# Expert outputs of a mixture-of-experts layer: gathered per token at the end, or added per expert into the residual stream

## The chip, the cores and the metric

The kernel runs on one core of one Trainium2 chip. Five engines work side by side, each on its own list of instructions, and wait for each other by semaphores: TensorE (PE; its weight loads are listed as PEld), VectorE (DVE), ScalarE (ACT), GpSimd (POOL) and SyncE (SP). SyncE and GpSimd also issue DMA transfers, which 16 DMA engines carry out. The metric is the time of the program on the device in microseconds; the profile gives the span from the first to the last instruction of one profiled execution.

## The reference

One layer of a vision transformer over 8 images. Tokens are embedded, a class token is put in front (1025 tokens of 128 values for each image), and two attention layers follow. Then each token is sent to two of 64 experts:

```
T = B * S;  E = wr.shape[1];  C = CAP_FACTOR * (T * TOP_K // E)     # 8 * 1025, 64, 512
probs = softmax(x2 @ wr);  gate_v, gate_i = top_k(probs, 2)
gate_v = gate_v / sum(gate_v)
pos  = rank of the token among those of its expert;  keep = pos < C
buf[ef, pos] += x2 * keep                                          # slots, 512 for each expert
h = gelu(buf @ w1 + b1);  y = h @ w2 + b2                          # per expert: 128 -> 512 -> 128
ys = y[ef, pos] * (gate * keep)
return x + ys.reshape(T, 2, H).sum(axis=1)                         # x: residual stream after attention
```

There are 16,400 pairs of token and expert, and 32,768 slots: about half of the slots stay empty.

## The kernel before, in words

Everything is written out by hand: each engine has one function that lists its instructions in order, and a table `STEP` (line 50) says at which of the 64 steps of an attention turn each small piece of work stands. There is no scheduler; waits are on named semaphores.

The program has three parts.

1. Attention, 16 turns (8 images by 2 layers). Beside the attention of one turn the pieces of the next and the last are done. In seven of these turns, and once after the last, an image is routed: VectorE finds the two experts, the rank within each and the gates (`route`, lines 1018 to 1082: the pieces `routa`, `routb`, `routc` at steps 59, 60 and 61), and GpSimd's `scatter` (line 1323) sends the normalised tokens `x2` into DRAM, tensor `slots_in`, by 18 indirect transfers of 128 rows of 512 bytes. A slot of an expert stands at row expert x 512 + rank. The image's residual stream goes to DRAM, tensor `stream`, as nine tiles of 128 rows: the class token in row 0 of the first tile (127 rows of that tile hold nothing of use), the 1024 tokens in the other eight.

2. Experts, two in each round of a loop. SyncE loads the inputs of an expert (`xin`), its weights (`w1t`, `w2t`) and its bias (`b2t`). TensorE transposes the inputs (`turn_slots`), multiplies up (`up`) and down (`down`). VectorE takes the transposed inputs and splits them and the weights in two parts (`take_slots`), and takes the output of `down` with the bias added (`take_down`, into `yout`, of which there are two; their memory is `hb`). GpSimd stores `yout` in DRAM, tensor `slots_out` (line 1381), and at the end of a round waits for both stores before it frees the buffers (`ysf`). The inputs' memory is `N`, the weights' `nT` and `ctxT`, the biases' a part of `x2`. `take_down` of an expert waits until the store of the expert two before has landed.

   VectorE's order in a round is `take_slots(2g)`, `take_down(2g-1)`, `take_slots(2g+1)`, `take_down(2g)`; TensorE's is `turn_slots(2g)`, `down(2g-1)`, `turn_slots(2g+1)`, `up(2g)`, `up(2g+1)`, `down(2g)`.

3. The end, per image. SyncE loads the image's stream, GpSimd gathers the two rows of each token from `slots_out` by 18 indirect transfers (line 1397), VectorE multiplies each by its gate and adds it (lines 1220 and 1225), and SyncE stores the sum in the output. Indices and gates were kept in SBUF since the routing (`gidx`, `gate`).

Of the kernel before, what the change touches and what calls it, by code (L numbers as in the profile page):

```python
# [16 lines left out]
P = 128  # L17
D = 128
# [24 lines left out]
GRP = 3 * C  # L43

# [78 lines left out]
def build(nc, x, cls_tok, pe, tokW, wq1, wk1, wv1, bq1, bk1, bv1, wo1, bo1,  # L123
          ln1g, ln1b, wq2, wk2, wv2, wo2, ln2g, ln2b, wr, w1, b1, w2, b2,
          ident_d, headmask_d, headmaskT_d, lower_d, iota_d, valid_d, out):
    ctx = ExitStack()
    with ctx:
# [6 lines left out]
        def sem(name):  # L134
# [3 lines left out]
        slots_in = nc.dram_tensor("slots_in", [SLOTS, D], F32).ap()  # L138
        stream = nc.dram_tensor("stream", [B * NT * P, D], F32).ap()
        slots_out = nc.dram_tensor("slots_out", [SLOTS, D], F32).ap()  # L140
# [29 lines left out]
        gidx = sb("gidx", [P, B, NT, TOPK], U32)  # L170
        gate = sb("gate", [P, B, NT, TOPK])
# [39 lines left out]
        x2 = sb("x2", [P, NT, D])  # L211
# [16 lines left out]
        xin = [N[:, 0:4, :], N[:, 4:8, :]]  # L228
# [7 lines left out]
        rows = [N, G[:, 0], x2, nT]  # L236
        fin = [hb[:, 0], hb[:, 1], ctxT[:, :, :],
               oh[:, :, :, :].rearrange("p k c e -> p (k c e)").rearrange("p (c d) -> p c d", d=D)]
# [3 lines left out]
        gi = sb("gi", [P, 4, NT, TOPK], U32)  # L242
        gg = sb("gg", [P, 4, NT, TOPK])
# [14 lines left out]
            st ln lnlink biased hi qclink ohr ohp bd cm ce cmk ctx x2 gd ge rlink consts ohs runlink oh scat sidx gated rden x2g pcs normg normn x2f res resd0 resd1  # L258
            wa0 wa1 wb0 wb1 bb0 bb1 xi0 xi1 tp xt xh wh ws hp gl yp yo yst0 yst1 done
            tick gi ga0 ga1 rs0 rs1 rs2 rs3 fin stored out0 out1 out2 out3 ysf""".split()  # L260
# [3 lines left out]
        CONSTS = 26  # L264
# [37 lines left out]
        def _(sp):  # L302
# [7 lines left out]
                     (wrt[:, :], wr), (lower[:, :], lower_d), (b1t[:, :, :], b1)]  # L310
# [104 lines left out]
            sp.wait_ge(s["yst0"], 16 * (E // 2))  # L415
            sp.wait_ge(s["yst1"], 16 * (E // 2))

            def load_stream(b, i):
                sp.dma_start(fin[i], stream[bass.ds(b * NT * P, NT * P), :].rearrange("(c p) d -> p c d", p=P)
                             ).then_inc(s["rs%d" % i], 16)  # L420

            with sp.Fori(0, B // 4) as g:
                for m in range(4):
                    load_stream(4 * g + m, m)
                for m in range(4):
                    b = 4 * g + m
                    sp.wait_ge(s["fin"], b + 3)
                    sp.dma_start(out[bass.ds(b, 1), 1:S + 1, :].rearrange("o (c p) d -> p (o c) d", p=P),
                                 fin[m][:, 1:NT, :]).then_inc(s["out%d" % m], 16)
                    sp.dma_start(out[bass.ds(b, 1), 0, :], fin[m][0:1, 0, :]).then_inc(s["out%d" % m], 16)  # L430
                for m in range(4):
                    sp.wait_ge(s["out%d" % m], 32 * g + 32)
                    sp.sem_inc(s["stored"], 1)
# [3 lines left out]
        def _(pe_):  # L437
# [223 lines left out]
            def turn_slots(e, g, i):  # L661
# [3 lines left out]
                for c in range(SC):  # L665
                    mm = pe_.transpose(psX[:, c * P:(c + 1) * P], xin[i][:, c, :], ident[:, :])  # L666
# [200 lines left out]
        def _(dve):  # L867
            dve.sem_inc(s["p1u"], TAKEN_0)
            dve.memset(G[:, 0, 0:SC, :], 0.0)
# [148 lines left out]
            def route(z, name, link):  # L1018
# [31 lines left out]
                elif name == "routa":  # L1050
                    link(dve.tensor_scalar(keep[:, :, :], pk[:, :, :], float(CAP), None, ALU.is_lt))

                    for k in range(TOPK):
                        dve.tensor_tensor(rt[:, 2 + k, :], keep[:, k, :], valid[:, :], ALU.mult)
                        dve.scalar_tensor_tensor(rt[:, 4 + k, :], e1[:, k, :], float(CAP), pk[:, k, :], ALU.mult,
                                                 ALU.add)
                        ins = dve.tensor_scalar(rt[:, 6 + k, :], pk[:, k, :], float(CAP - 1), None, ALU.min)
                    link(ins)
                    for k in range(TOPK):
                        dve.tensor_scalar(rt[:, 8 + k, :], rt[:, 2 + k, :], -OUT_OF_BOUNDS, OUT_OF_BOUNDS - CAP,  # L1060
                                          ALU.mult, ALU.add)
                        ins = dve.scalar_tensor_tensor(rt[:, 10 + k, :], e1[:, k, :], float(CAP), rt[:, 6 + k, :],
                                                       ALU.mult, ALU.add)
                    link(ins)
                elif name == "routb":
                    dve.wait_ge(s["x2f"], b + 1)
                    for k in range(TOPK):
                        dve.tensor_tensor(sidx[:, :, k], rt[:, 4 + k, :], rt[:, 8 + k, :], ALU.add)
                        ins = dve.tensor_scalar(gidx[:, bass.ds(b, 1), :, k].rearrange("p o c -> p (o c)"),
                                                rt[:, 10 + k, :], -float(CAP), 0.0, ALU.add, ALU.max)  # L1070
                    ins.then_inc(s["sidx"], 1)
                elif name == "routc":
# [9 lines left out]
                    ins.then_inc(s["gated"], 1)  # L1082

# [89 lines left out]
            dve.sem_inc(s["ws"], 2)  # L1173

# [287 lines left out]
```

## Time and profile before

| what | value |
|---|---|
| median of 3 runs (lowest, highest) | 2855.58 us (2850.81, 2866.26) |
| the profiled execution | 2853.66 us |
| its span | 2851.9 us |
| attention, with the last image's routing | 0 to about 2178 us |
| experts | about 2178 to 2641 us |
| end: gathers, sums, stores | about 2641 to 2852 us |

How it is read: the busy time of an engine says where work lies, the time line says what an engine waited for. A time line row has the start in us, the duration in us, the engine, the line of the kernel, the operation, the tile written and the tiles read, and in brackets how long the engine stood idle before it and who ended that. An engine's name with a q (SPq, POOLq) stands for its sequencer, which issues transfers and computes addresses.

### The profile page before, as it was taken

The numbers are of one execution on the slowest core, as the hardware profiler recorded it, in microseconds if no ns is written. First come the engines' busy times: TensorE is split into PE (matmuls) and PEld (weight loads), VectorE is DVE, ScalarE is ACT, GpSimd is POOL, SyncE is SP. The second block draws the span as 40 slices with busy tenths as digits, with TensorE's granted clock in tenths as the row PEclk, the third lists the DMA queues.
The fourth block names the chain that finished last, engine by engine and source line by source line (L and its number), as shares of the span: only waits on it lengthen the run. The fifth ranks groups of instructions, "written<-read, shape, count | busy, mean of one in ns | idle before, by whom it ended". The sixth has DMA issues, their size and how long they took to land.

```text
span 2851.9 us, 59587 instructions
## 1 busy us (share of the span) xinstructions
PE 2325.0 (82%) x17992; PEld 1259.4 (44%) x17992; DVE 1900.2 (67%) x4529; ACT 1614.0 (57%) x3289; POOL 729.8 (26%) x1090
## 2 busy tenths in 40 slices
PE   3878999999899999989999998999944999999000
PEld 2323334344333434433343443333423999999000
DVE  2867888887888888787888878788732444444122
ACT  1357777667677766667776666777721444444000
POOL 1152010342401034240103334010243111111766
PEclk9999999999999999999999999999966999999555
DMA  1363202121120212112021211202002555554442
GB/s 36 66 168 86 36 13 49 32 42 37 31 36 13 49 27 40 32 33 35 14 48 25 40 32 30 35 13 43 14 14 75 156 156 156 157 157 141 100 99 66
DMA packets 142013, 173.47 MB, mean 61 GB/s; under 512 B 27831, under 2 KB 101058, under 8 KB 141744
## 3 DMA queue, kind: packets, MB, share of 16 engines
q1 hardware_dynamic: 122288, 122.76, 19.5%
q0 software_dynamic: 19456, 47.37, 6.2%
q8 instruction: 138, 2.26, 0.3%
q14 instruction: 131, 1.07, 0.1%
HBM read 71.26 MB, written 51.91 MB: 43 GB/s over the span
## 4 chain that ended last, share of the span: by engine, by line
PE 42%; issue 30%; POOL 11%; DVE 11%; ACT 3%; SPq 2%; DMA 1%; DVEq 0%; POOLq 0%; ACTq 0%
PE ps L455 10%; PE ps L684 8%; PE psV L482 7%; DVE mxu L890 4%; POOL slots_in L1330 3%; PE ps L674 3%; PE ps L675 2%; PE ps L676 2%; PE psX L516 2%; POOL G L1397 1%; SPq L338 1%; POOL N L1397 1%; POOL sm L1264 1%; PE psX L666 1%; ACT pr L818 1%
## 5 line engine op out<-in xcount | busy, mean ns | idle before, releaser
L890 DVE TENSOR_REDUCE mxu<-ps 128x1 f32<-128x512 f32 x2048 | 1335.3, 683 | 346.1 <-PE ps L455 334.2
L818 ACT ACTIVATE pr<-ps 128x512 f32<-128x512 f32 x2048 | 1114.7, 594 | 396.1 <-PE ps L472 374.6
L455 PE MATMUL ps<-kst,qst 64*128 64x512 f32 x2048 | 821.4, 477 | 30.8 <-DVE mxu L890 10.2
L472 PE MATMUL ps<-qst,kst 64*128 64x512 f32 x2048 | 823.7, 471 | 25.3 <-ACT pr L818 14.8
L482 PE MATMUL psV<-pr,vt 128*32 128x256 f32 x8192 | 682.5, 406 | 7.2 <-ACT avs L727 4.1
L455 PEld LDWEIGHTS ps<-kst,qst 64*128 64x128 f32 x2048 | 336.7, 194 | 378.4 <-DVE mxu L890 276.0
L472 PEld LDWEIGHTS ps<-qst,kst 64*128 64x128 f32 x2048 | 335.4, 191 | 46.5 <-ACT pr L818 34.0
L482 PEld LDWEIGHTS psV<-pr,vt 128*32 128x32 f32 x8192 | 165.7, 110 | 371.4 <-issue 249.3
L1302 POOL TENSOR_TENSOR Ut<-vcb,pck 128x128 f32<-128x128 f32 x128 | 51.3, 410 | 853.6 <-ACT pck L711 837.5
L684 PE MATMUL ps<-ctxT,pr 128*128 128x128 f32 x2048 | 238.9, 275 | 0.0
L684 PEld LDWEIGHTS ps<-ctxT,pr 128*128 128x128 f32 x2048 | 236.1, 192 | 1.4
L1191 DVE TENSOR_TENSOR hb<-ps,x 128x512 f32<-128x512 f32 x64 | 44.3, 692 | 260.7 <-PE ps L684 260.7
L862 ACT ACT_TABLE_LOAD x32 | 41.1, 1283 | 291.2 <-PE ps L676 291.2
L1381 POOL DMA_DIRECT2D slots_out<-hb x64 | 48.2, 753 | 417.1 <-DVE hb L1191 398.5
L862 ACT ACTIVATE pr<-ps,b1t 128x512 f32<-128x512 f32 x256 | 153.2, 697 | 0.4
L1330 POOL DMA_INDIRECT slots_in<-x,sidx x144 | 140.8, 978 | 46.1 <-issue 46.1
L674 PE MATMUL ps<-kh,qh 128*128 128x512 f32 x256 | 116.1, 454 | 1.4
L675 PE MATMUL ps<-kh,ql 128*128 128x512 f32 x256 | 102.4, 400 | 0.0
L676 PE MATMUL ps<-kl,qh 128*128 128x512 f32 x256 | 102.0, 399 | 0.0
L1251 POOL TENSOR_TENSOR sm<-st 128x9 f32<-128x9 f32 x32 | 6.8, 212 | 322.9 <-DVE st L927 321.6
L674 PEld LDWEIGHTS ps<-kh,qh 128*128 128x128 f32 x256 | 79.7, 311 | 11.4 <-ACT pr L862 10.9
L675 PEld LDWEIGHTS ps<-kh,ql 128*128 128x128 f32 x256 | 81.0, 316 | 0.1
(222 smaller groups left out, 2592.1 us busy)
## 6 DMA issues: line engine op xcount, KB each, us to landing
qst<-qh SPq DMA_DIRECT2D x256, 64.0 KB
kst<-kh SPq DMA_DIRECT2D x256, 64.0 KB
slots_in<-G POOLq DMA_DIRECT2D x64, 256.0 KB, 5.0
N<-slots_in SPq DMA_DIRECT2D x64, 256.0 KB, 4.3
nT<-in_w SPq DMA_DIRECT2D x64, 256.0 KB, 4.4
ctxT<-in_w SPq DMA_DIRECT2D x64, 256.0 KB, 2.7
slots_out<-hb POOLq DMA_DIRECT2D x64, 256.0 KB, 3.8
qst<-ql SPq DMA_DIRECT2D x128, 64.0 KB
```

Source lines behind the costliest of these rows:

```text
L455: pe_.matmul(ps[:, 3 + u % 3, :], qst[half, h // 2, c * P:(c + 1) * P], kst[half, h // 2, 512 * i:512 * i + 512], start=True, stop=True).t ...
L472: pe_.matmul(ps[:, u % 3, :], kst[half, h // 2, c * P:(c + 1) * P], qst[half, h // 2, 512 * i:512 * i + 512], start=True, stop=True).then_ ...
L482: mm = pe_.matmul(psV[32 * j:32 * j + 32, 0:256], vt[:, w, c, h, :], pr[:, t % 4, 256 * j:256 * j + 256], start=(c == 0), stop=(c == NC - 1))
L516: mm = pe_.matmul(psX[:, :], (wq if name[0] == "q" else wk)[:, a, :], nT[:, 1 + 4 * i:5 + 4 * i, :].rearrange("p c s -> p (c s)"), start=T ...
L674: pe_.matmul(ps[:, f, :], w1h[i][:, f:F:FC], xh[i], start=True, stop=False)
L675: pe_.matmul(ps[:, f, :], w1l[i][:, f:F:FC], xh[i], start=False, stop=False)
L676: pe_.matmul(ps[:, f, :], w1h[i][:, f:F:FC], xl[i], start=False, stop=True).then_inc(s["hp"], 1)
L684: mm = pe_.matmul(ps[:, 4 + i, c * P:(c + 1) * P], hid[i][:, f, c * P:(c + 1) * P], w2t[i][:, f, :], start=(f == 0), stop=(f == FC - 1))
L818: act.activation(pr[:, t % 4, 512 * i:512 * i + 512], ps[:, (2 * t + i) % 3, :], ACT.Exp, scale=SCALE).then_inc(s["exp"], 1)
L862: act.activation(hid[i][:, f, :], ps[:, f, :], ACT.Gelu_apprx_tanh, bias=b1t[:, f, bass.ds(e, 1)]).then_inc(s["gl"], 1)
L890: dve.tensor_reduce(mxu[:, w, h, c, i:i + 1], ps[:, 3 + u % 3, :], AX_X, ALU.max).then_inc(s["p1u"], 1)
L1330: pool.indirect_dma_start(out=slots_in, out_offset=bass.IndirectOffsetOnAxis(ap=sidx[:, c, k:k + 1], axis=0), in_=x2[:, c, :], in_offset=N ...
```

## The change

- A row of `slots_in` has 132 values in place of 128: the token's row number in the stream plus 1, its two gates and its first expert (plus 1) stand behind the 128. They are written into the wider tile `x2w` by `routb` and `routc`, so that `scatter` now waits for `gated` as well as `sidx`. An empty slot has zeros there.
- A slot's place in SBUF is changed from tile-by-tile to four neighbouring slots for each partition, so that an expert's inputs are one contiguous piece of 2112 bytes for each partition.
- `take_slots` copies the four extra columns to `meta`. `take_down` finds from them the row of each slot (`oidx`; for an empty slot a row of the 127 unused ones of an image) and its gate (`og`: the first gate if this expert is the token's first, else the second; zero for an empty slot), and multiplies the output by the gate.
- GpSimd, in place of one store, issues four indirect transfers of 128 rows of 512 bytes that add `yout` onto `stream` in DRAM, and waits for all four before it goes on to the next expert (a token's two experts add onto the same row).
- The third part is gone. SyncE copies `stream` to the output from DRAM to DRAM: one transfer of 512 KB for each image and one for the eight class rows.

The core of the diff:

```
+ROW = D + 4
+TOK = NT * P
...
-        slots_in = nc.dram_tensor("slots_in", [SLOTS, D], F32).ap()
+        slots_in = nc.dram_tensor("slots_in", [SLOTS, ROW], F32).ap()
...
                     sp.wait_ge(s["tp"], e + 1)
-                    sp.dma_start(xin[i], slots_in[bass.ds(e * CAP, CAP), :].rearrange("(c p) d -> p c d", p=P)
+                    sp.wait_ge(s["mc"], e + 1)
+                    sp.dma_start(xflat[i], slots_in[bass.ds(e * CAP, CAP), :].rearrange("(p c) d -> p (c d)", p=P)
                                  ).then_inc(s["xi%d" % i], 16)
...
+            for i in range(2):
+                sp.wait_ge(s["yst%d" % i], 16 * SC * (E // 2))
+            for b in range(B):
+                sp.dma_start(out[b, 1:S + 1, :].rearrange("(p c) d -> p (c d)", p=P),
+                             stream[b * TOK + P:(b + 1) * TOK, :].rearrange("(p c) d -> p (c d)", p=P)
+                             ).then_inc(s["out"], 16)
+            sp.dma_start(out[:, 0, :], stream[:, :].rearrange("(b t) d -> b t d", t=TOK)[:, 0, :]
+                         ).then_inc(s["out"], 16)
+            sp.wait_ge(s["out"], 16 * (B + 1))
...
                 elif name == "routb":
...
+                    dve.wait_ge(s["tok"], b + 1)
+                    dve.tensor_copy(x2w[:, :, D], token[:, :])
+                    dve.tensor_copy(x2w[:, :, D + 3], e1[:, 0, :])
...
-                        ins = dve.tensor_tensor(gate[:, bass.ds(b, 1), :, k].rearrange("p o c -> p (o c)"),
-                                                rt[:, 3 + k, :], keep[:, k, :], ALU.mult)
+                        ins = dve.tensor_tensor(x2w[:, :, D + 1 + k], rt[:, 3 + k, :], keep[:, k, :], ALU.mult)
                     ins.then_inc(s["gated"], 1)
...
             def take_slots(e, g, i):
                 dve.wait_ge(s["tp"], e + 3)
+                dve.tensor_copy(meta[:, i, :, :], xin[i][:, :, D:ROW]).then_inc(s["mc"], 1)
...
                 dve.wait_ge(s["ysf"], e + 1)
+                dve.wait_ge(s["mc"], e + 3)
+                row, g0, g1, first = (meta[:, i, :, j] for j in range(4))
+                this = iota1[:, bass.ds(e, 1)]
+                dve.scalar_tensor_tensor(part[:, 0, :], row, 0.0, spare[:, :], ALU.is_equal, ALU.mult)
+                dve.scalar_tensor_tensor(part[:, 1, :], first, this, g0, ALU.is_equal, ALU.mult)
+                dve.scalar_tensor_tensor(part[:, 2, :], first, this, g1, ALU.not_equal, ALU.mult)
                 dve.tensor_tensor(yout[i], ps[:, 4 + i, :].rearrange("p (c d) -> p c d", d=D),
-                                  b2t[i].unsqueeze(1).broadcast_to([P, SC, D]), ALU.add).then_inc(s["yo"], 1)
+                                  b2t[i].unsqueeze(1).broadcast_to([P, SC, D]), ALU.add).then_inc(s["mk"], 1)
+                dve.wait_ge(s["mk"], 2 * e + 1)
+                dve.scalar_tensor_tensor(oidx[:, i, :], row, -1.0, part[:, 0, :], ALU.add, ALU.add)
+                dve.tensor_tensor(og[:, i, :], part[:, 1, :], part[:, 2, :], ALU.add).then_inc(s["mk"], 1)
+                dve.wait_ge(s["mk"], 2 * e + 2)
+                dve.tensor_tensor(yout[i], yout[i], og[:, i, :].unsqueeze(2).broadcast_to([P, SC, D]),
+                                  ALU.mult).then_inc(s["yo"], 1)
...
             def scatter(b):
                 pool.wait_ge(s["sidx"], b + 1)
+                pool.wait_ge(s["gated"], b + 1)
...
                     pool.wait_ge(s["yo"], e + 3)
-                    pool.dma_start(slots_out[bass.ds(e * CAP, CAP), :].rearrange("(c p) d -> p c d", p=P),
-                                   yout[i]).then_inc(s["yst%d" % i], 16)
-                for i in range(2):
-                    pool.wait_ge(s["yst%d" % i], 16 * g + 16)
+                    pool.wait_ge(s["tick"], B + 1 + e)
+                    pool.tensor_tensor(tick[:, :], tick[:, :], tick[:, :], ALU.mult).then_inc(s["tick"], 1)
+                    for c in range(SC):
+                        pool.indirect_dma_start(
+                            out=stream, out_offset=bass.IndirectOffsetOnAxis(ap=oidx[:, i, c:c + 1], axis=0),
+                            in_=yout[i][:, c, :], in_offset=None, bounds_check=last_row, oob_is_err=True,
+                            compute_op=ALU.add).then_inc(s["yst%d" % i], 16)
+                    pool.wait_ge(s["yst%d" % i], 16 * SC * g + 16 * SC)
                     pool.sem_inc(s["ysf"], 1)
```

With the gathers, their indices (`gidx`), the kept gates and six small operations of the routing for each image go.

Where the instructions stand in the expert loop. First GpSimd's loop before, two experts in a round (`hb` is the memory of `yout`; ISA and REGISTER_ALU rows are address and counter work of the sequencer):

```order
L1381 ISA [waits s_yo]
L1381 DMA slots_out<-hb 128x4x128
L1380 REGISTER_ALU
L1381 ISA [waits s_yo]
L1381 DMA slots_out<-hb 128x4x128
L1384 ISA
L1377 REGISTER_ALU [waits s_yst0,s_yst1]
L1377 COMPARE_AND_BRANCH
```

And the same loop now:

```order
L1368 REGISTER_ALU [waits s_yo]
L1369 TENSOR_TENSOR tick<-tick 128x1 [waits s_tick]
L1371 DMA stream<-hb,oidx 9216x128 x4
L1375 ISA
L1367 REGISTER_ALU [waits s_yst0]
L1368 REGISTER_ALU [waits s_yo]
L1369 TENSOR_TENSOR tick<-tick 128x1 [waits s_tick]
L1371 DMA stream<-hb,oidx 9216x128 x4
L1364 REGISTER_ALU [waits s_yst1]
L1364 COMPARE_AND_BRANCH
```

The wait for a landing (`yst`) stood once in a round, behind both stores; it now stands behind each expert's four transfers, ahead of the next expert's.

VectorE in the same loop before, one `take_slots` and the `take_down` behind it (`kh`, `kl` are the two parts of the inputs, `qh`, `ql` those of the weights, `ps` the accumulator of `down`, `x` the bias):

```order
L1178 ISA [waits s_tp]
L1179 CAST kh<-psX 128x512 [waits s_hp]
L1181 TENSOR_TENSOR kl<-psX,kh 128x512 [waits s_xh]
L1182 ISA
L1183 CAST qh<-nT 128x512 [waits s_wa0]
L1185 TENSOR_TENSOR ql<-nT,qh 128x512 [waits s_wh]
L1188 REGISTER_ALU
L1189 ISA [waits s_yp]
L1191 TENSOR_TENSOR hb<-ps,x 128x512 [waits s_ysf,s_bb1]
```

And now, from the end of `take_slots` on:

```order
L1181 TENSOR_TENSOR ql<-nT,qh 128x512 [waits s_wh]
L1184 REGISTER_ALU
L1185 ISA [waits s_yp]
L1190 SCALAR_TENSOR_TENSOR part<-meta,spare 128x4 [waits s_mc,s_ysf,s_bb1]
L1191 ISA
L1191 SCALAR_TENSOR_TENSOR part<-meta,iota 128x4
L1192 SCALAR_TENSOR_TENSOR part<-meta,iota 128x4
L1193 TENSOR_TENSOR hb<-ps,x2w 128x512
L1195 ISA
L1196 SCALAR_TENSOR_TENSOR oidx<-meta,part 128x4 [waits s_mk]
L1197 TENSOR_TENSOR og<-part 128x4
```

Behind these two small operations stand one more register instruction and the multiply `hb<-hb,og 128x512`, which waits for `mk` again. All of it stands behind the wait for `down` (`yp`) and ahead of the next expert's inputs on VectorE.

## Rows read from the trace of the kernel before

**Rows 1.** Busy time by stretch: engine busy (instructions), clock, DMA share, GB/s.

```profile
2100.00:2200.00 100.00, 26.91 (x156) 23.67 (x156) 24.79 (x90) 9.44 (x17) 42.66 (x57) 0.57 0.15 45
2200.00:2640.00 440.00, 437.78 (x2966) 426.73 (x2965) 184.03 (x306) 188.17 (x279) 46.58 (x62) 1.00 0.51 154
2640.00:2852.00 212.00, 0.00 (x0) 0.00 (x0) 41.68 (x160) 0.00 (x0) 146.89 (x153) 0.51 0.38 88
```

**Rows 2.** Time line, both ends of the tail: start, duration, engine, line, operation.

```profile
2640.56 0.75 POOL L1381 DMA_DIRECT2D slots_out<-hb  x1 [2.82 <-DVE hb L1191]
...
2643.65 1.04 SPq L419 DMA_DIRECT2D hb<-stream  x2
...
2848.80 0.30 SPq L430 DMA_DIRECT2D out<-oh  x1
```

**Rows 3.** Time line of GpSimd, first two stores of expert outputs.

```profile
2196.41 0.83 POOL L1381 DMA_DIRECT2D slots_out<-hb  x1 [20.38 <-DVE hb L1191]
2200.55 0.79 POOL L1381 DMA_DIRECT2D slots_out<-hb  x1 [3.31 <-DVE hb L1191]
```

**Rows 4.** Time line of one pair of experts, VectorE and TensorE.

```profile
2398.19 0.69 DVE L1191 TENSOR_TENSOR hb<-ps,x 128x512 f32<-128x512 f32 x1 [1.12 <-PE ps L684]
...
2398.80 0.68 DVE L1179 CAST kh<-psX 128x512 fp32r<-128x512 f32 x1
...
2400.57 0.69 DVE L1185 TENSOR_TENSOR ql<-nT,qh 128x512 fp32r<-128x512 f32 x1
...
2401.40 0.62 PE L674 MATMUL ps<-kh,qh 128*128 128x512 f32 x1
...
2404.44 3.73 PE L684 MATMUL ps<-ctxT,pr 128*128 128x128 f32 x32
...
2408.21 0.69 DVE L1191 TENSOR_TENSOR hb<-ps,x 128x512 f32<-128x512 f32 x1 [6.94 <-PE ps L684]
```

**Rows 5.** DMA in the tail: GB/s in 40 slices; the software queue's packets.

```profile
GB/s 64 276 236 63 51 42 109 97 50 49 51 151 50 50 43 121 84 50 50 0 122 209 291 105 45 51 152 50 49 49 139 63 50 45 55 148 50 50 12 99
...
q0 software_dynamic: 4688, 9.71, 23.2%
```

**Rows 6.** Time line of GpSimd at a scatter into slots.

```profile
2152.91 0.19 POOL L1327 TENSOR_TENSOR tick<-tick 128x1 f32<-128x1 f32 x1 [3.13 <-DVE gidx L1069]
...
2157.19 0.98 POOL L1330 DMA_INDIRECT slots_in<-x,sidx  x1 [0.30 <-issue]
```

**Rows 7.** GpSimd after scatters: time line, idle before in brackets; total (us, times).

```profile
634.40 0.40 POOL L1302 TENSOR_TENSOR Ut<-vcb,pck 128x128 f32<-128x128 f32 x1 [1.54 <-DMA slots_in<-x,sidx]
...
1769.57 0.40 POOL L1302 TENSOR_TENSOR Ut<-vcb,pck 128x128 f32<-128x128 f32 x1 [3.33 <-DMA slots_in<-x,sidx]
...
  DMA slots_in<-x,sidx: 11.6, 6
```

**Rows 8.** Line 1381, the stores of expert outputs (durations in ns).

```profile
L1381 POOLq FUSED_REGOPS  x64: 52/58/66, 2195.7 to 2639.9; - x64
...
L1381 POOL DMA_DIRECT2D slots_out<-hb x64: 750/750/834, 2196.4 to 2640.6; - x64
...
DMA to landing us min/median/max: 2.7/3.8/4.9
```

**Rows 9.** Time line of VectorE, small operations of the routing.

```profile
2151.73 0.16 DVE L1055 SCALAR_TENSOR_TENSOR rt<-e,pk 128x9 f32<-128x9 f32 x1
2151.80 0.17 DVE L1057 TENSOR_SCALAR rt<-pk 128x9 f32<-128x9 f32 x1
2152.00 0.17 DVE L1060 TENSOR_SCALAR rt<-rt 128x9 f32<-128x9 f32 x1
```

**Rows 10.** Time line around a scatter inside the attention stage.

```profile
1743.12 0.19 POOL L1327 TENSOR_TENSOR tick<-tick 128x1 f32<-128x1 f32 x1 [6.66 <-DVE gidx L1069]
...
1745.28 0.28 DVE L1080 TENSOR_TENSOR gate<-rt,keep 128x9 f32 x2
...
1774.31 1.26 ACT L715 ACTIVATE G<-hb,sm 128x128 f32<-128x128 f32 x3 [1.11 <-POOL sm L1267]
```

More of the change, by code:

```diff
@@ L124, in build @@
           ln1g, ln1b, wq2, wk2, wv2, wo2, ln2g, ln2b, wr, w1, b1, w2, b2,
-          ident_d, headmask_d, headmaskT_d, lower_d, iota_d, valid_d, out):
+          ident_d, headmask_d, headmaskT_d, lower_d, iota_d, valid_d, token_d, spare_d, out):
     ctx = ExitStack()
@@ L167, in build @@
         clst = sb("clst", [P, D])
-        gidx = sb("gidx", [P, B, NT, TOPK], U32)
-        gate = sb("gate", [P, B, NT, TOPK])
+        token = sb("token", [P, NT])
+        spare = sb("spare", [P, SC])
         xT = sb("xT", [F_IN, S])
@@ L210, in build @@
         crd = sb("crd", [P, 1])
-        x2 = sb("x2", [P, NT, D])
+        x2w = sb("x2w", [P, NT, ROW])
+        x2 = x2w[:, :, 0:D]
         lg = sb("lg", [P, NT, E])
@@ L227, in build @@
         w2t = [ctxT[:, 0:4, :], ctxT[:, 4:8, :]]
-        xin = [N[:, 0:4, :], N[:, 4:8, :]]
+        wide = N[:, :, :].rearrange("p c d -> p (c d)")
+        xflat = [wide[:, SC * ROW * i:SC * ROW * (i + 1)] for i in range(2)]
+        xin = [t.rearrange("p (c r) -> p c r", r=ROW) for t in xflat]
         xh, xl = ([t[:, 512 * i:512 * i + 512] for i in range(2)] for t in (kh, kl))
@@ L241, in build @@
         tick = sb("tick", [P, 1])
-        gi = sb("gi", [P, 4, NT, TOPK], U32)
-        gg = sb("gg", [P, 4, NT, TOPK])
+        meta = sb("meta", [P, 2, SC, 4])
+        part = sb("part", [P, 3, SC])
+        oidx = sb("oidx", [P, 2, SC], U32)
+        og = sb("og", [P, 2, SC])
         ps = psum("ps", [P, 6, 512])
@@ L257, in build @@
             xfull xfree stk0 stk1 stk2 stk3 mrow0 mrow1 p1 p1u mr p2 exp av avs pd pe ut
-            st ln lnlink biased hi qclink ohr ohp bd cm ce cmk ctx x2 gd ge rlink consts ohs runlink oh scat sidx gated rden x2g pcs normg normn x2f res resd0 resd1
+            st ln lnlink biased hi qclink ohr ohp bd cm ce cmk ctx x2 gd ge tok rlink consts ohs runlink oh scat sidx gated rden x2g pcs normg normn x2f res resd0 resd1
             wa0 wa1 wb0 wb1 bb0 bb1 xi0 xi1 tp xt xh wh ws hp gl yp yo yst0 yst1 done
-            tick gi ga0 ga1 rs0 rs1 rs2 rs3 fin stored out0 out1 out2 out3 ysf""".split()
+            tick mc mk out ysf""".split()
         s = {n: sem("s_" + n) for n in names}
         LN_LINKS, QC_LINKS, R_LINKS, RUN_LINKS = 6, 7, 10, 10
-        CONSTS = 26
+        CONSTS = 28
         STK = 16 * (12 + 2)
@@ L309, in _ @@
                      (g2[:, :], ln2g.broadcast_to([P, D])), (c2[:, :], ln2b.broadcast_to([P, D])),
-                     (wrt[:, :], wr), (lower[:, :], lower_d), (b1t[:, :, :], b1)]
+                     (wrt[:, :], wr), (lower[:, :], lower_d), (b1t[:, :, :], b1), (token[:, :], token_d),
+                     (spare[:, :], spare_d)]
             assert len(loads) == CONSTS
@@ L413, in _ @@
                     sp.dma_start(b2t[i], b2[bass.ds(e, 1), :].broadcast_to([P, D])).then_inc(s["bb%d" % i], 16)
[L415 to L433, printed above, removed]
+            for i in range(2):
[7 more added lines that the diff above has]
+            sp.wait_ge(s["out"], 16 * (B + 1))
         @block.tensor
@@ L1449 @@
         "iota_d": np.tile(np.arange(1, E + 1, dtype=np.float32), (P, 1)),
+        "token_d": (np.arange(NT, dtype=np.float32)[None, :] * P + np.arange(P, dtype=np.float32)[:, None] + 1),
+        "spare_d": np.array([[1 + (TOK * c + p if p else TOK * (c + SC) + 1) for c in range(SC)] for p in range(P)],
+                            np.float32),
         "valid_d": np.concatenate([np.eye(P, 1, dtype=np.float32), np.ones((P, NC), np.float32)], axis=1),
```

74 lines of the change are left out of this document (16 added, 58 removed).

## The prediction, made before the run

> **What bounds the kernel now.** I read the busy time by stretch first [rows 1]: between 2200 and 2640 us TensorE is busy 437.78 of 440 us (the 64 experts), and between 2640 and 2852 us it does nothing, while GpSimd is busy 146.89 us. That last stretch is the chain of gathers. The time line of its two ends [rows 2] gives its length: the last expert output is put out at 2640.56, SyncE goes on at 2643.65 when it has landed, and the span ends at 2851.9. So 208.3 us pass in which only rows are fetched, scaled and stored. Next comes the pace of the expert stage. Stores of expert outputs start at 2196.41 and 2200.55 [rows 3] and the last at 2640.56: (2640.56 - 2196.41 - 4.14) / 31 = 14.2 us for a pair of experts, 7.1 for one. The reader should keep that number: everything that the change puts into the expert stage has 7.1 us for each expert on GpSimd, and on VectorE whatever the time line of one pair [rows 4] leaves.
>
> The sum is made against the profiled execution, 2853.66 us (1.8 outside the span), 1.9 under the median of 2855.58.
>
> **What goes.** The whole tail, 208.3 us: 144 gathers, the multiply-adds, the stores from SBUF. 64 plain stores of 256 KB go as well; they lie beside TensorE and give nothing.
>
> **What comes at the end.** One copy of 4.2 MB from DRAM to DRAM, issued as eight large transfers and a small one. The trace shows no such copy. Nearest row: the tail's own traffic peaks at 291 GB/s in slices of 5.3 us [rows 5], where it loads the stream. At 250 GB/s the bytes take 17 us, and with 0.5 for the first issue and 2.8 for landing (the last store, issued until 2849.1 [rows 2], ends the span at 2851.9) I take 20. Bounds: 12 if it runs at twice that rate, 37 if a copy that reads and writes DRAM runs at half.
>
> **GpSimd in the expert stage.** For one expert it now runs a small operation, issues four indirect transfers of 128 rows, waits until all four have landed, and only then frees the buffer and turns to the next expert. Nothing overlaps within GpSimd: this is a serial period. The scatters of before show its first part [rows 6]: the small operation at 2152.91, the fourth transfer issued from 2157.19 for 0.98, so 5.26 us. For the landing after that: GpSimd waited for plain scatters 1.54 us in one turn and 3.33 at worst, 11.6 in six turns [rows 7], so 1.7 in the other five; the 256 KB stores of the expert stage, in the traffic that the new ones will have, land 3.8 us after the start of an issue of 0.75 [rows 8], so 3.05. An accumulating transfer stands nowhere in the trace. Below, it cannot gain on a plain scatter, since it writes the same rows: 1.54. Above I double the loaded store, 6.1, and let each issue take 0.3 more. I take 3.05, because the traffic beside it is what that row has, plus 0.1 for waking up (two register instructions of 0.05 [rows 8]). The period is 5.26 + 3.05 + 0.1 = 8.4 us, against 7.1 available. GpSimd becomes the bound of the stage; its bounds are 6.9 and 12.7.
>
> The Trainium skill (Collectives: The Full Stack, section "The bandwidth ceiling: the fold count and why AG ≠ RS ≠ AR") says that an adding transfer costs no more for the add but needs two reads for a write, on the same ring, so half the rate where that ring binds. In the tail, 144 gathers kept q0 busy 23.2% of 16 engines for 212 us [rows 5], which is 0.34 us for one on all engines; by that rule each would need 0.34 more, which the 1.28 us from one issue to the next hides for all but the last of four: 64 x 0.34 = 22 us on top of the sum. No run here shows it yet.
>
> **VectorE in the expert stage.** The time line of a pair [rows 4] shows a chain that has little slack: taking an output 0.61 (2398.19 to 2398.80), taking the inputs of an expert 2.46 (2398.80 to 2401.26), twice each, then the second up-projection 3.04 (2401.40 to 2404.44) and the down-projection until its output is taken 3.77 (to 2408.21): 1.22 + 4.92 + 3.04 + 3.77 = 12.95 of 14.2 us. Now taking an output has three small operations before it, two after, and a multiply over 128x512. Small operations that are independent start 0.07 apart, dependent ones 0.20 [rows 9]; the multiply takes 0.69 like the other element-wise operations of that size. 0.24 + 0.69 + 0.28 + 0.04 + 0.69 = 1.95, with three register instructions 2.1, so 1.5 more; the copy of the four extra columns adds 0.1. The chain is 12.95 + 3.0 + 0.2 = 16.15 us for a pair, 8.08 for an expert: also over 7.1, but under 8.4. What queues behind the longer step is the next expert's inputs on VectorE and, behind them, TensorE's up-projection. If the small operations cost only half, the chain is 15.4.
>
> **The attention stage.** Scattering tokens into slots now waits for the gates too. In one of its turns GpSimd starts at 1743.12 while the gates are written from 1745.28 on [rows 10]: 2.4 us later. That turn's GpSimd then works on a normalisation for which ScalarE already waits 1.11 us (the row at 1774.31), so there is no cover there. There are seven scatters inside the loop; three of them come before a turn in which ScalarE normalises, and the others have steps to spare. Bounds 0 and 7; I take 2.5. Before the experts start, the last scatter waits for the gates as well: 0.5. The inputs arrive in rows of 2112 bytes instead of 512, and rows of 528 go into the slots; both lie under other work, and I cost them at nothing.
>
> **Sum.** First scatter at 2196.41 + 2.5 + 0.5 + 1.5 (longer output step) = 2200.9. 64 experts by 8.4 = 537.6, to 2738.5. Copy out 20, to 2758.5, and 1.8 outside: 2760 us. The tail gives back 208, the expert stage takes about 95.
>
> **Rivals.**
> (a) VectorE's chain is the bound, because accumulating scatters land as a plain one does (period 6.9 to 8.1). Then 31 pairs by 16.15 + 5.6 for the last odd expert + 6.9 + 20 from 2200.9: 2734, with 1.8 2736. For it: the 1.7 us of five plain scatters. Against it: the DMA engines are 0.51 busy in the expert stage [rows 1], so a transfer shares them.
> (b) Slower: each scatter period is over 9.86 us, where 64 of them use up what the tail gave ((2853.66 - 1.8 - 20 - 2200.9) / 64). That needs 4.5 us of landing after the last issue, or issues of 1.3 instead of 0.98 us with a landing of 3.2. The mechanism: an adding transfer first fetches the row from DRAM, adds, and writes it, so a second trip stands before the write; TensorE waits for GpSimd's buffers. With the landing doubled the period is 11.5 and the time 2200.9 + 736 + 20 + 1.8 = 2959. For it: the trace shows no such transfer, and everything behind it is serial. Against it: eight rows for each engine overlap in one transfer, so that only one more trip is paid, not eight. The Trainium skill (DMA: Bandwidth & Descriptors, "Two DMAs through the same engine are not ordered") describes adds on one ring as pipelined, the second fetched before the first is written; no run here shows it.
> (c) Between: a period of 9.6 to 10.1, which eats the tail's gain almost exactly, 2845 to 2868.
>
> **How the numbers follow.** Forecast, a period of 8.1 to 9.6 on GpSimd: 0.46, its own range 2741 to 2837. (a) 0.24, (c) 0.07, (b) 0.23. A measurement of this kernel can tell about 0.5% from no change, 14 us. Faster is forecast and (a): 0.70; within 0.5%: 0.07; slower 0.23. The range begins under (a), with a chain of 15.75 and a copy of 10 us (2712), and reaches into (b) to a period of 10.3 (2885), which leaves 0.17 above and little below.
>
> **What would show it.** Right: in the expert stage GpSimd issues four transfers 1.28 apart, then idles 3 us for their landing, without a wait for VectorE; pairs are 16.8 us apart; TensorE shows gaps before up-projections; some 20 us lie between the last landing and the end. Wrong: issues longer than 1 us or idle times over 4.5 us after them (b); GpSimd waiting for VectorE's multiply while pairs stand 16 us apart (a); a copy of over 37 us at the end.

## The result, and the profile after

The changed kernel takes 2885.81 us in the median of four runs (2882.58 to 2893.47), the kernel before 2859.43 on the same chip: a ratio of 1.0098, with a 95% interval of 1.0061 to 1.0134. It is one per cent slower, where 2760 us, a gain, were forecast. The time of 2885.81 lies just outside the range of 2712 to 2885 and on the other side of the kernel before. The profiled execution took 2882.58 us, of which the span is 2880.8.

Busy time by stretch, after (the columns as in [rows 1]):

```profile
2200.00:2640.00 440.00, 335.20 (x2011) 307.71 (x2011) 186.49 (x504) 134.55 (x188) 270.47 (x210) 0.89 0.52 107
2640.00:2860.00 220.00, 156.44 (x936) 142.91 (x934) 83.52 (x230) 60.42 (x85) 135.00 (x105) 0.84 0.48 95
```

Where TensorE was busy 437.78 of 440 us [rows 1], it now idles a quarter of the time, and the expert stage fills the time that the tail of gathers had. The tail is gone, as forecast: the last landing is followed by the copy alone. The time line of SyncE at the end (start, duration), which answers to [rows 2]:

```profile
2864.28 5.87 SPq L423 DMA_DIRECT2D out<-stream  x8
2870.19 0.67 SPq L426 DMA_DIRECT2D out<-stream  x1
```

From the first issue at 2864.28 to the end of the span pass 16.5 us; 20 were forecast. So the whole difference was made between the first group of scatters and 2864. The time line of GpSimd for the start of the last scatter into slots, for the first adding group, and for one expert in the middle with the starts of the next two (in brackets the idle time before, and what ended it), which answers to [rows 3, 6]:

```profile
2144.98 0.19 POOL L1314 TENSOR_TENSOR tick<-tick 128x1 f32<-128x1 f32 x1 [3.73 <-issue]
...
2190.38 0.19 POOL L1369 TENSOR_TENSOR tick<-tick 128x1 f32<-128x1 f32 x1 [21.93 <-DVE hb L1199]
...
2506.21 0.19 POOL L1369 TENSOR_TENSOR tick<-tick 128x1 f32<-128x1 f32 x1 [2.31 <-DMA stream<-hb,oidx]
2506.87 1.56 POOL L1371 DMA_INDIRECT stream<-hb,oidx  x1 [0.48 <-issue]
2508.74 1.55 POOL L1371 DMA_INDIRECT stream<-hb,oidx  x1 [0.30 <-issue]
2510.59 1.56 POOL L1371 DMA_INDIRECT stream<-hb,oidx  x1 [0.30 <-issue]
2512.45 1.55 POOL L1371 DMA_INDIRECT stream<-hb,oidx  x1 [0.30 <-issue]
2516.86 0.19 POOL L1369 TENSOR_TENSOR tick<-tick 128x1 f32<-128x1 f32 x1 [2.85 <-DMA stream<-hb,oidx]
...
2527.08 0.19 POOL L1369 TENSOR_TENSOR tick<-tick 128x1 f32<-128x1 f32 x1 [2.27 <-DMA stream<-hb,oidx]
```

This is the serial period of the prediction, step for step, and GpSimd never waits for VectorE in it after the first expert: all 63 later waits are for a landing. But an adding transfer is issued in 1.56 us where the plain scatter took 0.98 [rows 6]. All 256 of them, by their line (durations in ns as minimum, median, maximum; then the idle time before them, who waited for them, and the landing), which answers to [rows 7, 8]:

```profile
L1371 POOL DMA_INDIRECT stream<-hb,oidx x256: 1547/1556/2032, 2191.1 to 2861.0; - x128
its engine sat idle before it (us, times) until:
  issue: 91.6, 256
who waited for it (us, times):
  POOL tick L1369: 166.1, 63
...
DMA to landing us min/median/max: 3.1/3.3/4.7
```

The page gives 402.4 us busy for this line, 1.57 on average. From the first group at 2190.4 to the last landing at 2864.3 are 673.9 us, 10.53 for each of 64 experts. That is 0.19 for the small operation, 0.48 before the first issue, 4 x 1.57 for the issues and 3 x 0.30 between them: 7.86; the rest is 2.67, and the line's own 166.1 / 63 = 2.64 us of waiting for the landing says the same. Only 7.1 us were available.

VectorE's longer step took 2.02 us, from 2505.78 to 2507.80, against the 2.1 of the prediction. In this row of its time line it waits for GpSimd's release (POOLq), not the other way round:

```profile
2505.78 0.16 DVE L1190 SCALAR_TENSOR_TENSOR part<-meta,spare 128x4 f32<-128x4 f32 x1 [2.71 <-POOLq L1376]
...
2507.19 0.69 DVE L1199 TENSOR_TENSOR hb<-hb,og 128x512 f32<-128x512 f32 x1
2507.80 0.17 DVE L1173 COPY meta<-N 128x16 f32<-128x16 f32 x1
```

### The profile page after: what moved, and what is told of

Its sections match the earlier page's. It is cut to its first block and busy times, and to the rows that moved or that the text cites. A ratio compares the mean times of both kernels' runs of the same rounds, so it can differ in the third digit from the quotient of the medians.

```text
span 2880.8 us, 59998 instructions
## 1 busy us (share of the span) xinstructions
PE 2375.9 (82%) x17992; PEld 1286.6 (45%) x17992; DVE 1949.4 (68%) x4793; ACT 1628.8 (57%) x3289; POOL 936.3 (33%) x1194
## 5 line engine op out<-in xcount | busy, mean ns | idle before, releaser
L1371 POOL DMA_INDIRECT stream<-hb,oidx x256 | 402.4, 1572 | 91.6 <-issue 91.6
L1190 DVE SCALAR_TENSOR_TENSOR part<-meta,spare 128x4 f32<-128x4 f32 x64 | 10.5, 163 | 379.9 <-PE ps L679 275.2
L857 ACT ACTIVATE pr<-ps,b1t 128x512 f32<-128x512 f32 x256 | 165.8, 688 | 178.6 <-PE ps L671 177.3
L669 PE MATMUL ps<-kh,qh 128*128 128x512 f32 x256 | 136.8, 534 | 150.7 <-DVE ql L1181 149.5
L1317 POOL DMA_INDIRECT slots_in<-x2w,sidx x144 | 140.8, 978 | 48.3 <-issue 48.3
L670 PE MATMUL ps<-kh,ql 128*128 128x512 f32 x256 | 122.7, 479 | 0.0
L671 PE MATMUL ps<-kl,qh 128*128 128x512 f32 x256 | 121.9, 476 | 0.0
L1295 POOL TENSOR_TENSOR ohs<-oh 128x576 bf16<-128x576 f32 x8 | 11.3, 1414 | 242.2 <-DVE oh L1038 242.2
```

Source lines behind the costliest of these rows:

```text
L669: pe_.matmul(ps[:, f, :], w1h[i][:, f:F:FC], xh[i], start=True, stop=False)
L670: pe_.matmul(ps[:, f, :], w1l[i][:, f:F:FC], xh[i], start=False, stop=False)
L671: pe_.matmul(ps[:, f, :], w1h[i][:, f:F:FC], xl[i], start=False, stop=True).then_inc(s["hp"], 1)
L857: act.activation(hid[i][:, f, :], ps[:, f, :], ACT.Gelu_apprx_tanh, bias=b1t[:, f, bass.ds(e, 1)]).then_inc(s["gl"], 1)
L1317: pool.indirect_dma_start(out=slots_in, out_offset=bass.IndirectOffsetOnAxis(ap=sidx[:, c, k:k + 1], axis=0), in_=x2w[:, c, :], in_offset= ...
L1371: pool.indirect_dma_start(out=stream, out_offset=bass.IndirectOffsetOnAxis(ap=oidx[:, i, c:c + 1], axis=0), in_=yout[i][:, c, :], in_offse ...
```

## The experiments

Ten kernels ran in three groups, each beside the kernel before on the same chip (2861.49, 2859.72 and 2856.41 us); the ratios below are to it. The theory from the profile after: GpSimd's period is the bound, and the issue of an adding transfer is what made it long. Rivals: the landing, the test of the row numbers, or VectorE's longer chain.

**The add alone.** The rows are written over what lies there instead of being added.

```
-  bounds_check=last_row, oob_is_err=True, compute_op=ALU.add)
+  bounds_check=last_row, oob_is_err=True)
```

> The changed kernel with its four transfers per expert writing the rows instead of adding them (the residual is overwritten, so that part of the sum is left out). Theory: the add makes the issue long. Then an issue falls from 1.56 to 0.98 us as in the scatters into slots, a GpSimd period is 0.19 + 0.48 + 4 x 0.98 + 3 x 0.30 + 2.6 = 8.1 us (VectorE's chain of 8.08 is as long), and the time is 2190 + 64 x 8.2 + 17 + 2 = 2734 us, 2720 to 2750. Rival: the issue is long because the target is the stream in DRAM with an error on rows out of bounds; then it stays at 1.56 and the time at 2840 to 2886.

Measured 2766.86 us (2766.36 to 2767.58), ratio 0.9672 (0.9653 to 0.9690). By the line of the scatters and that of the small operation ahead of each group:

```profile
L1371 POOL DMA_INDIRECT stream<-hb,oidx x256: 967/975/1420, 2187.1 to 2746.1; - x128
...
  POOL tick L1369: 196.7, 63
...
DMA to landing us min/median/max: 2.2/2.5/5.3
...
L1369 POOL TENSOR_TENSOR tick<-tick x64: 187/188/448, 2186.4 to 2741.6; 128x1 f32<-128x1 f32 x64
```

The issue falls to 0.97, which is 256 x 0.60 = 153 us; the time falls by 119. It came out above the theory's range, because the wait did not get shorter with the landing: 196.7 / 63 = 3.12 us instead of 2.64, which takes 30 us back. The period is 8.81, (2741.6 - 2186.4) / 63 between the first and last group. The add is the price, and it stands in GpSimd's issue. With the forecast's own 0.98 for an issue the kernel lands at 2767, against the forecast of 2760. That they lie so near is in part luck: the period was 8.81 instead of 8.4, 26 us more over 64 experts, and the first group came at 2186.4 instead of 2200.9.

**The test of the row numbers.** The transfers skip numbers out of bounds instead of reporting an error; the numbers are still tested.

```
-  bounds_check=last_row, oob_is_err=True, compute_op=ALU.add)
+  bounds_check=last_row, oob_is_err=False, compute_op=ALU.add)
```

> The changed kernel with rows out of bounds skipped rather than reported (there are none). Theory (the add makes the issue long): issues stay at 1.56 us, 2875 to 2895 us. Rival (the error check makes it long): issues of 0.98 us, about 2734 us.

Measured 2888.28 us in one run, issues 1.556 us in the median as in the changed kernel:

```profile
L1371 POOL DMA_INDIRECT stream<-hb,oidx x256: 1547/1556/2079, 2196.3 to 2867.2; - x128
```

Reporting an error costs nothing that shows over skipping. The test itself stays in both; it stands in the run without the add too, with issues of 0.97, so that it is not what made the issue long.

**The wait for the landing.** Odd experts add onto a second copy of the stream, and a group waits only for the expert before the last. The stream is stored twice before the experts, and the second copy is not added into the output.

```
-  pool.indirect_dma_start(out=stream, ..., compute_op=ALU.add)
-  pool.wait_ge(s["yst%d" % i], 16 * SC * g + 16 * SC)      # this expert has landed
+  pool.indirect_dma_start(out=(stream, stream2)[i], ..., compute_op=ALU.add)
+  pool.wait_ge(s["yst0"], 16 * SC * g)                      # the expert before has landed
```

> Adds stay, but odd experts add onto a second copy of the stream, so that an expert's transfers need not wait for the landing of the expert before (the second copy is left out of the output). Theory: the period of 10.5 us is 7.9 of issue work on GpSimd plus 2.6 of waiting for the landing, and only the second part goes: 7.9 to 8.2 us for an expert, where VectorE's chain of 8.08 stands too; 2195 + 64 x 8.1 + 4 + 17 + 2 = 2736 us, 2720 to 2755. Rival: the DMA engines can add no faster than one expert in 10.5 us; then transfers land later and later behind their issue and the time stays at 2870 to 2890.

Measured 2722.89 us (2720.63 to 2724.76), ratio 0.9516 (0.9497 to 0.9536). GpSimd's time line, first operations of three groups:

```profile
2511.09 0.19 POOL L1370 TENSOR_TENSOR tick<-tick 128x1 f32<-128x1 f32 x1 [0.24 <-DVE hb L1202]
...
2518.68 0.76 POOL L1370 TENSOR_TENSOR tick<-tick 128x1 f32<-128x1 f32 x1
...
2526.99 0.19 POOL L1370 TENSOR_TENSOR tick<-tick 128x1 f32<-128x1 f32 x1 [0.25 <-DVE hb L1202]
```

A pair takes 15.90 us. GpSimd's issue part, 2 x 7.86 = 15.72, and VectorE's chain, forecast at 16.15, are now almost level: GpSimd waits 0.24 us for VectorE in a pair. The issues are about as long as in the changed kernel (1.55 to 1.77 us), and the wait for the landing is what separates the two, 163 us. So it took both to eat the tail's gain: with the long issue alone (this run) or the wait alone (the run without the add) the kernel stays 3 to 5% under the kernel before.

**VectorE's share.** The multiply by the gate is left out, so rows are added unscaled.

> The changed kernel without the multiply by the gates on VectorE (outputs are added unscaled): 0.7 us less on VectorE for each expert. Theory: GpSimd's serial period sets the pace and VectorE waits for it, so nothing changes: 2878 to 2890 us. Rival: VectorE's longer output step is part of the pace: up to 64 x 0.7 = 45 us less, 2840 us.

Measured 2864.39 us (2860.65 to 2881.78), ratio 1.0018 (1.0000 to 1.0036): 21 us under the changed kernel, where none were expected, and nearly half of what the rival would give. By the line of the small operation:

```profile
  DMA stream<-hb,oidx: 151.0, 63
```

GpSimd still waits for landings alone, so VectorE is not the bound; but it waits 151.0 us for them instead of 166.1, and starts 2.5 us earlier. The theory missed that the wait for the landing can change when VectorE's work does; what links the two is not shown by this run.

**What the landing meets.** The same kernel with weight loads of an eighth of the bytes.

```
-  sp.dma_start(w1t[i], w1[bass.ds(e * D, D), :])
+  sp.dma_start(w1t[i][0:16, :], w1[bass.ds(e * D, 16), :])     # w2t likewise
```

> The changed kernel, but each expert's weight loads fill 16 of 128 partitions only, so that an eighth of the bytes moves (the experts compute with the weights that are left there). Theory (the landing of the adding transfers, 2.64 us of waiting for an expert, is lengthened by the weight loads beside it): the wait falls to about 2.2, the issues stay at 1.57, the time to some 2857. Rival (landing does not depend on the loads): 2.64 and 2886, unchanged. If the issues themselves were lengthened by the loads, they would fall below 1.5 and the time under 2800.

Measured 2859.22 us (2850.69 to 2863.97), ratio 0.9996 (0.9982 to 1.0009); the same line:

```profile
  DMA stream<-hb,oidx: 136.5, 63
```

2.17 us for an expert where 2.2 was expected, with issues of 1.556 us as before. The loads lengthen the landing by 0.47 us for each expert in the mean, 64 x 0.47 = 30 us in all, and do not touch the issue. The changed kernel's time line shows the same from another side. Of the two experts of a round, the wait for the first one's landing averages 3.03 us and for the second one's 2.23 (2.85 and 2.27 in the rows above); with light loads they are 2.02 and 2.32. In that round the loads of the next inputs and weights are issued from 2509.45 to 2511.15, and the DMA engines move 201 GB/s during the first wait and 44 during the second. The other two runs differ mainly in the first landing as well, 2.58 us without the multiply and 3.81 without the add. That fits, if it matters where a group falls among the loads; moving a group alone was not tried.

**The earlier start.** The kernel before, with only the clearing of the slots in one contiguous stretch for each partition.

```
-  slots_in[e * CAP:(e + 1) * CAP, :].rearrange("(c p) d -> p c d", p=P)
+  slots_in[e * CAP:(e + 1) * CAP, :].rearrange("(p c) d -> p (c d)", p=P)
```

> The kernel before, with one piece of the change alone: the clearing of the slots writes a contiguous stretch per partition instead of rows of 512 bytes. Theory (the stall of 12.86 us behind the first eight clearing stores held the start of attention, and the changed kernel's first scatters came 8 to 10 us earlier than forecast for that reason): 6 to 7 us less than before, some 2852, first routing operation at about 603 instead of 609.7. Rival (the earlier start came from another piece of the change): no change, 2858 to 2860.

Measured 2848.66 us (2840.29 to 2856.78), ratio 0.9954 (0.9937 to 0.9970), so 9 to 18 us less. The first routing operation starts at 599.34, earlier than the 603 expected. GpSimd's time line of the kernel before, clearing stores (the third row ends a stall), then of this run, with its first store of expert outputs:

```profile
120.69 6.23 POOL L1348 DMA_DIRECT2D slots_in<-G  x8
...
173.61 5.25 POOL L1348 DMA_DIRECT2D slots_in<-G  x7
191.72 0.76 POOL L1348 DMA_DIRECT2D slots_in<-G  x1 [12.86 <-issue]
```

```profile
120.90 4.54 POOL L1348 DMA_DIRECT2D slots_in<-G  x8
...
170.60 4.30 POOL L1348 DMA_DIRECT2D slots_in<-G  x8
...
2192.28 0.83 POOL L1381 DMA_DIRECT2D slots_out<-hb  x1 [20.62 <-DVE hb L1191]
```

Eight stores are issued in 4.3 to 4.5 instead of 6.0 to 6.2 us, and the stall of 12.86 is gone. In the profiled execution 4.1 us of it reach the first store of expert outputs (2192.28 against 2196.41 [rows 3]); the repeated runs show more than the 6 to 7 expected. The changed kernel clears its slots in the same way, so that this gain is in its time too.

**What the longer issue goes by.** Of an expert's four transfers one moves 64 rows, one 32, one 96, one 128; every second plain scatter moves 64.

> The changed kernel, but of the four adding transfers of an expert one moves 64 rows, one 32, one 96 and one all 128, and of the plain scatters into slots every second one moves 64 rows instead of 128; the rows left out are not moved at all. It measures what the longer issue goes by. Theory (GpSimd prepares the adding transfer piece by piece: 144 packets in 1.56 us against 32 packets in 0.97, so 5.3 ns a packet and 0.80 fixed): 64 rows (80 packets) 1.22 us, 32 rows 1.05, 96 rows 1.39, 128 rows 1.56. Rival (an adding transfer is dearer by a fixed amount and does not go by rows): 1.56 for all four. Third possibility (all of the issue goes by rows): 0.78, 0.39, 1.17, 1.56, and a plain scatter of 64 rows at 0.49.

One run, 2862.45 us. By line (durations in ns; 64, 32, 96 and 128 rows with the add, then plain with 128 and 64):

```profile
L1373 POOL DMA_INDIRECT stream<-hb,oidx x64: 1427/1433/1468, 2189.2 to 2835.5; - x64
...
L1377 POOL DMA_INDIRECT stream<-hb,oidx x64: 1336/1345/1448, 2191.0 to 2837.2; - x64
...
L1381 POOL DMA_INDIRECT stream<-hb,oidx x64: 1428/1446/1941, 2192.7 to 2838.9; - x64
...
L1385 POOL DMA_INDIRECT stream<-hb,oidx x64: 1555/1566/1857, 2194.4 to 2840.6; - x64
...
L1316 POOL DMA_INDIRECT slots_in<-x2w,sidx x72: 967/972/1104, 602.4 to 2164.0; - x72
...
L1320 POOL DMA_INDIRECT slots_in<-x2w,sidx x72: 907/912/944, 603.9 to 2165.3; - x72
```

All three expectations miss; the fixed amount comes nearest. From 32 to 128 rows the adding issue grows by 0.22 us, in uneven steps (0.09, 0.01 and 0.12 for 32 rows each). A straight line gives roughly 2.3 ns a row and leaves 1.27 us at no rows; the plain one grows by 0.9 ns a row from 0.85. By this estimate, some 0.42 of the 0.59 us that the add costs at 128 rows come with the transfer and some 0.17 with its rows. Moving the same rows in smaller transfers would take longer.

**A version without adds in the transfers.** Plain scatters write scaled rows to a separate area, first choices in one half, second choices in the other, so no two transfers touch a row and two experts can be in flight. At the end both halves are loaded, added by VectorE to a stream preloaded in SBUF, and stored. Empty slots get a number out of bounds and are skipped: by the bytes of the software queue 18 KB are moved for a transfer (3.14 MB in 172), where the changed kernel moves 66 (16.46 MB in 251). That is some 28% of the rows; more slots stay empty than the half named at the start.

```
-  pool.indirect_dma_start(out=stream, ..., oob_is_err=True, compute_op=ALU.add)
+  pool.indirect_dma_start(out=parts, ..., oob_is_err=False)
...
+  dve.tensor_tensor(y, y, base[b], ALU.add)
+  dve.tensor_tensor(y, y, flat[2 * b + 1], ALU.add)
```

> No adds in the transfers: plain scatters write each expert's rows, scaled, into a separate DRAM area, first choices in one half and second choices in the other, so that no two transfers touch the same row; two experts are in flight; the residual stream is loaded to SBUF beside the experts; at the end both halves are loaded, added by VectorE and stored. Theory (issues of 0.97 us and no landing to wait for leave VectorE's chain of 15.9 us a pair as the bound): 2190 + 31 x 15.9 + 15 + 52 for the end = about 2750, range 2730 to 2765: the pace of the run with two streams, and 30 us more at its end. Rival (the plain scatters of 528 rows and the clearing of the areas cost the attention stage and the loads more than that): over 2780.

Measured 2769.27 us (2758.39 to 2774.41), ratio 0.9688 (0.9672 to 0.9703), just over the theory's range. GpSimd's first operations of two pairs, one after the other:

```profile
2511.74 0.19 POOL L1412 TENSOR_TENSOR tick<-tick 128x1 f32<-128x1 f32 x1 [5.38 <-DVE hb L1229]
...
2527.96 0.19 POOL L1412 TENSOR_TENSOR tick<-tick 128x1 f32<-128x1 f32 x1 [4.63 <-DVE hb L1229]
```

Pairs take 16.22 us, and GpSimd waits 4.6 to 5.4 us in each for VectorE: this is a chain of VectorE close to the 16.15 of the forecast, with one small operation more for each expert. The issues are as long as those of the plain scatters, 0.97 us in the median, though most rows are skipped. The first group starts 9 us later than in the changed kernel, at 2199.56.

**The gate on ScalarE.** The same, with four activations for an expert in place of VectorE's multiply.

> The same as the run with separate areas, but the multiply by the gate is done on ScalarE (four activations for an expert) instead of VectorE. Theory (VectorE's chain, not GpSimd, sets the pace once the landings are not waited for): pairs fall from 15.9 to about 14.4 us and the time to some 2700, range 2690 to 2725. Rival (GpSimd's issues or TensorE set 15 us or more): 2730 to 2750.

Measured 2759.22 us (2752.43 to 2766.90), ratio 0.9649 (0.9627 to 0.9670): both expectations miss, with pairs of 15.8 us instead of 14.4 (2500.78 to 2516.57), and a first group at 2210.39, 11 us later than in the version before it. The chain of VectorE lost the 0.69 us of the multiply, but it now met another wait, for GpSimd to pass on a landing that it looks at only after four more issues (waits between 2250 and 2600 us: total, times, longest):

```profile
DVE part L1234 <- POOLq L1438: 17.7, 22, 3.4
```

**The landing passed on directly.** VectorE waits for the earlier expert's rows itself, and GpSimd waits for no landing any more.

```
-  dve.wait_ge(s["ysf"], e + 1)                    # GpSimd passes it on
+  dve.wait_ge(s["yst%d" % i], 16 * SC * g)        # the transfers' own semaphore
```

> The run with separate areas and the gate on ScalarE, but VectorE waits for the landing of an earlier expert's rows itself, instead of for GpSimd to pass it on after four more issues. Theory (of the 15.8 us for a pair TensorE works 14.3; VectorE's wait for GpSimd, 17.7 us in 22 turns, is 0.8 of the rest): pairs of 15.0 us, 31 x 0.8 = 25 us less, some 2734, range 2722 to 2745. Rival (the wait only hides another, as for the rows' landing): 2755 to 2762.

Measured 2738.19 us (2734.95 to 2746.30), ratio 0.9591 (0.9569 to 0.9614). GpSimd's first operations of two even experts, and the busy time of the expert stage:

```profile
2504.34 0.19 POOL L1430 TENSOR_TENSOR tick<-tick 128x1 f32<-128x1 f32 x1 [3.10 <-ACT hb L891]
...
2519.68 0.19 POOL L1430 TENSOR_TENSOR tick<-tick 128x1 f32<-128x1 f32 x1 [3.10 <-ACT hb L891]
```

```profile
2200.00:2640.00 440.00, 414.52 (x2753) 398.01 (x2753) 219.87 (x681) 227.02 (x457) 245.10 (x280) 1.00 0.43 129
```

Pairs take 15.34 us, near the 15.0 expected, and TensorE is busy 414.52 of 440 us again. This is the fastest of the versions that leave nothing out: 4.1% under the kernel before and, by the two ratios, 5% under the changed one. Its first group starts at 2212.90, 22.5 us later than in the changed kernel; why the three versions without adds start their experts late was not tried.

## Why the prediction was wrong

The step that failed is the first part of GpSimd's period, "so 5.26 us" for the small operation and four issues. It took the issue of an adding transfer at the plain scatter's 0.98 us [rows 6], although the text said that such a transfer stands nowhere in the trace. Only the landing was priced as unknown; the issue got 0.3 more as an upper bound and nothing as a value. It measured 1.57, 0.59 more, so the part is 7.86 and not 5.26: 64 x 2.60 = 166 us. Of these some 147 are the issues; the other 20 are a longer gap between the small operation and the first issue (0.48 us, at the scatter of [rows 6] 0.17), which is there without the add too. The run without the add shows that the term, not the mechanism, was at fault: with issues of 0.97 the same kernel takes 2767. The prediction's own sign for being wrong, issues longer than 1 us, is the one that came.

The first issue of that scatter, in the time line of the kernel before:

```profile
2153.27 1.07 POOL L1330 DMA_INDIRECT slots_in<-x,sidx  x1 [0.17 <-issue]
```

The other terms, in the order of the sum:

- The tail went, all 208 us of it, as forecast.
- The copy at the end took 16.5 us instead of 20: 3.5 less.
- The landing was taken at 3.05 + 0.1 and measured 2.67: 64 x 0.48 = 31 us less. The row it was read from [rows 8] was half a microsecond too high for it; the reason given, the traffic beside it, is what the run with light loads shows.
- The first group was forecast at 2200.9 and came at 2190.4. The clearing of the slots, which the change writes in contiguous stretches too, stands in no term of the prediction; alone it made the kernel before 0.5% faster and brought 4.1 of these 10.5 us in its profiled execution. The rest stays open. From the last scatter into slots to the first group pass 45.4 us, where 43.5 passed before [rows 3, 6]: the 2 us forecast for that stretch are there. The scatter itself starts at 2144.98 instead of 2152.91, so the 2.5 us for the gates in the attention stage do not show.
- VectorE's chain, 16.15 us for a pair, was about right: 15.90 with two streams, where GpSimd waits for it in each pair, and 16.22 in the first version without adds, whose chain has two small operations more in a pair.

Together 166 - 3.5 - 31 - 10.5 = 121 us, and 2760 + 121 = 2881, against the 2882.58 of the profiled execution. Two numbers of the text do not follow from its own sum: a period of 9.6 gives 2837, where rival (c) begins at 2845, and 10.3 gives 2882, where the range ends at 2885. Neither changes the account.

Rival (b) had the right condition and the wrong reason. The condition was a period over 9.86, "issues of 1.3 instead of 0.98 us with a landing of 3.2"; what came was 1.57 with 2.64. The mechanism it named, a second trip before the write, is not seen in the wait: it is 2.64 us with the add and 3.12 without.

The software queue and the traffic of DRAM, from the pages of the changed kernel and of the run without the add:

```profile
q0 software_dynamic: 46592, 38.60, 7.8%
HBM read 61.84 MB, written 52.73 MB: 40 GB/s over the span
...
q0 software_dynamic: 17920, 38.60, 3.8%
HBM read 61.84 MB, written 52.73 MB: 41 GB/s over the span
```

With the add the queue carries 112 packets more for a transfer, and (0.078 x 2880.8 - 0.038 x 2764.7) / 256 = 0.47 us more on all 16 engines, where the prediction estimated 0.34. The rule quoted there from the Trainium skill (Collectives: The Full Stack, section "The bandwidth ceiling: the fold count and why AG ≠ RS ≠ AR"), two reads for a write, is stated for the reducing step of a ReduceScatter. For the adding transfer the trace agrees with it in the time on the engines, but the bytes read from DRAM are counted the same with and without the add, so the second read itself is not shown. The 22 us that it would have put on top of the sum do not show in the wait, and GpSimd's issue, where the time was lost, is not in it.

What stays open: which work in GpSimd makes an adding issue longer. The run with fewer rows shows how much comes with the transfer and how much with its rows, not what it is.

## What to carry to other kernels

Where an operation of a new kind stands in a serial period, every part of it, the issuing engine's time too, needs its own bounds, and each is multiplied by the length of the chain: 0.59 us here became 0.59 x 256 = 151. Ask first for what the order between the transfers is needed: separate destinations let the transfers of two experts overlap, and adding two loaded tiles at the end (34.8 us from the first load at 2700.29 to the end of the span at 2735.1, in the fastest version) cost less than the adds in the transfers. A release should be waited for by whom it concerns; passed on by an engine with a list of its own, it came late here (pairs of 15.8 instead of 15.34 us).

## What the runs showed of the hardware that was not expected

- An accumulating indirect transfer of 128 rows of 512 bytes is issued by GpSimd in 1.56 us, a plain one in 0.97; with 32 rows it still takes 1.35.
- It lands 3.3 us after the start of the issue, the plain one 2.5 (medians); yet the wait behind the fourth is 2.64 us with the add and 3.12 without. Weight loads beside it lengthen that wait by 0.47 in the mean, nearly all of it at the first of the two experts of a round.
- Clearing stores of 256 KB in pieces of 512 bytes were issued in 6.0 to 6.2 us for eight, with a stall of 12.86 us among them; in contiguous stretches eight took 4.3 to 4.5, and no stall shows.
- The copy from DRAM to DRAM ran at a mean of 254 GB/s from its first issue to the end of the span, 4.2 MB in 16.5 us.
- TensorE's granted clock was 1.00, the upper of its two levels, in the expert stage before [rows 1] and in the version with direct waits. In the two stretches after, in which it idled a quarter of the time, the means are 0.89 and 0.84. In one round of them TensorE was busy 0.41 us between 2506 and 2510, was then granted 0.50, the lower level, from 2510 to 2514 while it worked again, and 1.00 from 2516 on. It cost nothing that shows, since GpSimd, which set the pace, never waited for TensorE or VectorE after the first expert.
